# Expert stage in four parts of 4, 12, 12 and 4 rows, and the state-space triangles of a sequence scaled in one row

### What does this kernel compute?

```python
def _moe(x, w_router, wg, wu, wd):
    B, S, E = x.shape
    xf = x.reshape(-1, E)
    logits = xf @ w_router
    probs = jax.nn.softmax(logits, axis=-1)
    topw, topi = jax.lax.top_k(probs, TOP_K)
    topw = topw / jnp.sum(topw, axis=-1, keepdims=True)
    combine = jnp.sum(jax.nn.one_hot(topi, NUM_EXPERTS, dtype=xf.dtype) * topw[..., None], axis=1)
    g = jax.nn.silu(jnp.einsum('td,xdh->txh', xf, wg))
    u = jnp.einsum('td,xdh->txh', xf, wu)
    eo = jnp.einsum('txh,xhd->txd', g * u, wd)
    out = jnp.einsum('txd,tx->td', eo, combine)
    return out.reshape(B, S, E)
...
h = x + _attention(_rmsnorm(x, g1), wq, wk, wv, wo)
y = h + _moe(_rmsnorm(h, g2), w_router, wg, wu, wd)
```

### What does the change do?

The tokens of the expert stage are cut into four parts of 4, 12, 12 and 4 rows, with 15, 31, 31 and 15 tiles, 92 in all. Parts one and two are routed ahead of the tile loop. The routing of parts three and four and the adding of `h` to `x` become generators, from which VectorE takes three pieces in each turn of the tile loop; the exponentials and the counts for these parts are issued by ScalarE and TensorE in fixed turns of the loop. The gathered results have 16 places, as before, and rows are added in the loop from turn 48 on. Twelve of the 32 rows are normalized by ScalarE instead of VectorE, and twenty instead of sixteen by GpSimd. In the state-space stage VectorE scales the triangles of all four tiles of a sequence ahead of its first tile, into four buffers instead of two. The body of `route` is otherwise the same instructions over fewer rows, with the division by the sum of the exponentials moved ahead of the counts.

```diff
-SLOT_TILES = SEQS * TILES + 8 - 1
+PART_ROWS = (4, 12, 12, 4)
+PART_TILES = tuple(2 * n + 8 - 1 for n in PART_ROWS)
...
-    ROWS, HALVES, PICKS = SEQS * TILES, 2, 2
-    HALF = ROWS // HALVES
-    PART = SLOT_TILES
-    TOTAL = HALVES * PART
+    ROWS, PICKS, PLACES = SEQS * TILES, 2, 16
+    FIRST_ROW = [sum(PART_ROWS[:n]) for n in range(len(PART_ROWS) + 1)]
+    FIRST_TILE = [sum(PART_TILES[:n]) for n in range(len(PART_TILES) + 1)]
+    MOST_ROWS, MOST_TILES = max(PART_ROWS), max(PART_TILES)
+    TOTAL = sum(PART_TILES)
+
+    GROUPS_OF = ((0, 1), (1, 4), (4, 8))
+
+    EARLY_SEQS = 5
     DEPTH, AHEAD = 6, 4
+
+    EXPONENTIALS, COUNTS = {3: 2, 18: 3}, {4: 2, 19: 3}
+    part_of_row = lambda row: next(n for n, _ in enumerate(PART_ROWS) if row < FIRST_ROW[n + 1])
+    part_of_tile = lambda i: next(n for n, _ in enumerate(PART_ROWS) if i < FIRST_TILE[n + 1])
...
+                def take_logits(group):
+                    first, last = GROUPS_OF[group]
+                    dve.wait_ge(logits_done, last)
+                    nc.vector.tensor_copy(logits[:, first * TILES:last * TILES, :],
+                                          p_logits[group][:, 0:(last - first) * TILES * EXPERTS].rearrange("p (t e) -> p t e", e=EXPERTS)).then_inc(logits_taken, 1)
+                    dve.wait_ge(logits_taken, group + 1)
...
+                take_logits(0)
+                for _ in route(0):
+                    pass
+                take_logits(1)
+                for _ in route(1):
+                    pass
+                take_logits(2)
+
+                def rest():
+                    for part in range(2, len(PART_ROWS)):
+                        yield from route(part)
+                    step.end()
+                    for s in range(SEQS):
+                        rows = slice(s * TILES, (s + 1) * TILES)
+                        nc.vector.tensor_tensor(k.x[:, rows, :], k.x[:, rows, :], k.h[:, rows, :], ALU.add).then_inc(h_added, 1)
+                        for _ in range(3):
+                            yield
...
+                when = [max(48, FIRST_TILE[part_of_row(row) + 1] + 7) + 4 * (row - FIRST_ROW[part_of_row(row)]) // 3 for row in range(ROWS)]
+                others, row = rest(), 0
...
                     if i >= 2:
                         take_result(i - 2)
-                    ready = i - PART - 6
-                    if ready >= 0 and ready % 2 == 0 and ready // 2 < HALF:
-                        add_picked(ready // 2)
-                for row in range(HALF, ROWS):
+                    for _ in range(3):
+                        next(others, None)
+                    while row < ROWS and when[row] <= i:
+                        add_picked(row)
+                        row += 1
+                for row in range(row, ROWS):
                     add_picked(row)
                 dve.wait_ge(second_added, ROWS)
...
-                for row in range(HALF):
+                for row in range(EARLY_SEQS * TILES):
...
-                pool.wait_ge(k.slots_cleared, 32)
-                for half in range(HALVES):
-                    pool.wait_ge(slot_ready, half + 1)
-                    if half == 0:
-                        pool.wait_ge(hr_ready, HALF // TILES)
-                    else:
-                        pool.wait_ge(later_hr_ready, HALF // TILES)
-                    for row in range(half * HALF, (half + 1) * HALF):
+                pool.wait_ge(k.slots_cleared, 16 * len(PART_ROWS))
+                for part in range(len(PART_ROWS)):
+                    pool.wait_ge(slot_ready, part + 1)
+                    pool.wait_ge(hr_ready, min(EARLY_SEQS, -(-FIRST_ROW[part + 1] // TILES)))
+                    if FIRST_ROW[part + 1] > EARLY_SEQS * TILES:
+                        pool.wait_ge(later_hr_ready, -(-FIRST_ROW[part + 1] // TILES) - EARLY_SEQS)
+                    for row in range(FIRST_ROW[part], FIRST_ROW[part + 1]):
                         for n in range(PICKS):
                             at = bass.IndirectOffsetOnAxis(ap=slot[:, n, row:row + 1], axis=0)
-                            nc.gpsimd.indirect_dma_start(out=rows_in[half][:, :], out_offset=at, in_=hr[:, row, :], in_offset=None).then_inc(sent[half], 16)
-                for half in range(HALVES):
+                            nc.gpsimd.indirect_dma_start(out=rows_in[part][:, :], out_offset=at, in_=hr[:, row, :], in_offset=None).then_inc(sent[part], 16)
+                for part in range(len(PART_ROWS)):
                     for n in range(DEPTH):
-                        pool.wait_ge(stored[n], last_store(half, n) * 16)
-                    for row in range(half * HALF, (half + 1) * HALF):
-                        if half > 0:
-                            pool.wait_ge(second_added, row - HALF + 1)
+                        pool.wait_ge(stored[n], last_store(part, n) * 16)
+                    for row in range(FIRST_ROW[part], FIRST_ROW[part + 1]):
+                        if row >= PLACES:
+                            pool.wait_ge(second_added, row - PLACES + 1)
                         for n in range(PICKS):
                             at = bass.IndirectOffsetOnAxis(ap=slot[:, n, row:row + 1], axis=0)
-                            nc.gpsimd.indirect_dma_start(out=picked[:, n, row % HALF, :], out_offset=None, in_=rows_out[half][:, :], in_offset=at).then_inc(fetched[row % HALF], 16)
-                for n in range(HALF):
-                    pool.wait_ge(fetched[n], (used + 1) * HALVES * PICKS * 16)
+                            nc.gpsimd.indirect_dma_start(out=picked[:, n, row % PLACES, :], out_offset=None, in_=rows_out[part][:, :],
+                                                         in_offset=at).then_inc(fetched[row % PLACES], 16)
...
-                exponentials(0)
+                    if s == 0:
+                        act.wait_ge(norm.vector_step, norm.steps_after[1])
+                        for row in range(EARLY_SEQS * TILES, ROWS):
+                            ins = nc.scalar.activation(hr[:, row, :], k.h[:, row, :], ACT.Identity, scale=norm.rstd[0][:, row:row + 1], bias=k.const(0.0))
+                            if row % TILES == TILES - 1:
+                                ins.then_inc(later_hr_ready, 1)
+                    if s == 1:
+                        exponentials(0)
                 exponentials(1)
...
-                def count_rows(half):
-                    pe.wait_ge(held_ready, half + 1)
-                    mm(p_count[half][:, 0:P], w("ones"), held[:, :], start=True, stop=True)
-                    mm(p_count[half][:, P:2 * P], w("causal"), held[:, :], start=True, stop=True).then_inc(counted, 1)
+                def count_rows(part):
+                    pe.wait_ge(held_ready, part + 1)
+                    if part > 0:
+                        pe.wait_ge(slot_ready, part)
+                    size = PART_ROWS[part] * EXPERTS
+                    mm(p_count[:, 0:size], w("ones"), held_[:, 0:size], start=True, stop=True)
+                    mm(p_count[:, P:P + size], w("causal"), held_[:, 0:size], start=True, stop=True).then_inc(counted, 1)
...
                 turn_rows(0)
-                for s in range(SEQS):
+                route_rows(0)
+                turn_rows(1)
+                for s in range(1, SEQS):
+                    if s == 2:
+                        count_rows(0)
                     if s + 1 < SEQS:
                         turn_rows(s + 1)
                     route_rows(s)
-                    if s == 5:
-                        count_rows(0)
                 count_rows(1)
...
-        after_da, seg = sb("after_da", [P, 2, H, P]), sb("seg", [P, 2, H, P])
+        after_da, seg = sb("after_da", [P, TILES, H, P]), sb("seg", [P, 2, H, P])
...
                         if c == 0:
                             dve.wait_ge(da_ready, s + 1)
-                        for h in range(H):
-                            last = nc.vector.tensor_scalar(after_da[:, b, h, :], w("after"), da[:, c, h:h + 1], None, ALU.mult)
-                        last.then_inc(after_ready, 1)
+                            for at in range(TILES):
+                                for h in range(H):
+                                    last = nc.vector.tensor_scalar(after_da[:, at, h, :], w("after"), da[:, at, h:h + 1], None, ALU.mult)
+                                last.then_inc(after_ready, 1)
...
-                            last = mm(p_seg[:, h * P:(h + 1) * P], after_da[:, c % 2, h, :], w("causal"), start=True, stop=True)
+                            last = mm(p_seg[:, h * P:(h + 1) * P], after_da[:, c, h, :], w("causal"), start=True, stop=True)
```

More of the change, by code:

```diff
@@ L1849, in expert_stage, with last_store, tile_rows @@
         h_added, first_added, second_added = sem("h_added"), sem("first_added"), sem("second_added")
-        p_t, p_logits, p_count = k.banks[0:2], k.banks[2:4], k.banks[4:6]
+        p_t, p_logits, p_count = k.banks[0:2], k.banks[2:5], k.banks[5]
```

(100 more changed lines are left out.)

71 lines of the change are left out of this document (34 added, 37 removed).

### What did one profiled run look like?

One profiled execution on the slowest core, in us unless ns is written; L12 is line 12 of the kernel. 1 busy time (PEld: TensorE's weight loads), 2 busy tenths in 40 slices (PEclk: granted clock), 3 DMA queues, 4 the chain that ended last, 5 costly groups with the idle time before them and its releaser, 6 DMA issues. The chain is left out here.

```text
span 3572.2 us, 55927 instructions
## 1 busy us (share of the span) xinstructions
PE 2573.1 (72%) x18864; PEld 1495.5 (42%) x18864; DVE 2174.4 (61%) x6702; ACT 1458.4 (41%) x2217; POOL 730.9 (20%) x1102
## 2 busy tenths in 40 slices
PE   6876977775989999917777649456666377775592
PEld 2323645554634444402222338345556122223482
DVE  4345856667756666736777545376676466775453
ACT  2433533332545555414555436233333154553461
POOL 0000000000000000025554363300000355543633
PEclk9996989997999999957888679767787577886796
DMA  2000000000000000053233023100000133320232
GB/s 94 0 0 1 0 1 0 0 0 1 0 1 0 0 0 0 1 169 72 52 58 72 1 76 86 49 1 0 0 0 0 36 72 72 60 49 6 79 87 64
DMA packets 100760, 112.68 MB, mean 32 GB/s; under 512 B 13424, under 2 KB 92528, under 8 KB 98416
## 3 DMA queue, kind: packets, MB, share of 16 engines
q1 hardware_dynamic: 90352, 68.59, 7.0%
q10 hardware_dynamic: 2048, 25.17, 4.4%
q0 software_dynamic: 8192, 16.79, 1.6%
HBM read 58.98 MB, written 50.99 MB: 31 GB/s over the span
## 5 line engine op out<-in xcount | busy, mean ns | idle before, releaser
L1330 DVE CUSTOM_DVE_ANT_0 bank<-bank,late 128x512 f32<-128x512 f32 (+3 forms) x1024 | 473.2, 520 | 244.2 <-PE bank L1651 241.8
L1521 ACT ACTIVATE attn_weights<-bank 128x1024 f32<-128x1024 f32 (+1 forms) x384 | 338.7, 882 | 319.3 <-PE bank L1692 241.4
L1408 POOL TENSOR_SCALAR attn_xr<-x,attn_outer_mean_var,attn_outer_rstd 128x128 f32<-128x128 f32 x64 | 50.8, 796 | 1573.7 <-DVE attn_outer_rstd L293 1573.7
L1441 POOL TENSOR_SCALAR_AFFINE_SELECT attn_weights<-attn_weights 128x256 f32<-128x256 f32 x512 | 202.9, 409 | 367.5 <-ACT attn_weights L1521 363.9
L1692 PE MATMUL bank<-attn_stack 50*128 50x512 bf16 (+3 forms) x1024 | 153.7, 339 | 143.0 <-ACT attn_weights L1521 141.9
L1717 PE MATMUL bank<-attn_weights,attn_vals 128*32 128x512 f32 (+3 forms) x2048 | 235.0, 564 | 5.7 <-DVE attn_turned L1322 3.1
L1651 PE MATMUL bank<-attn_stack 48*128 48x512 bf16 (+3 forms) x1024 | 155.8, 346 | 100.4 <-DMA attn_stack<-attn_scratch 85.4
L1100 ACT ACTIVATE taylor_weights<-bank,consts 128x1024 f32<-128x1024 f32 (+1 forms) x192 | 176.2, 969 | 111.8 <-PE bank L1160 111.8
L1037 DVE SCALAR_TENSOR_TENSOR taylor_weights<-taylor_weights,early 128x1024 f32<-128x1024 f32 (+1 forms) x192 | 191.6, 1038 | 6.3 <-ACT taylor_weights L1100 2.5
L1050 DVE RECIPROCAL taylor_den<-taylor_den 128x512 f32<-128x512 f32 x32 | 107.3, 3353 | 124.7 <-ACT taylor_den L1106 124.7
L1961 DVE TENSOR_TENSOR moe_prod<-bank,moe_gate 128x384 f32<-128x384 f32 x156 | 87.0, 558 | 142.2 <-ACT moe_gate L2053 136.4
(11 more groups left out here) (441 smaller groups left out, 5892.7 us busy)
## 6 DMA issues: line engine op xcount, KB each, us to landing
attn_stack<-attn_scratch ACTq DMA_DIRECT2D x32, 768.0 KB
attn_scratch<-attn_parts SPq DMA_DIRECT2D x64, 192.0 KB, 2.8
moe_xin<-slot_rows_in SPq DMA_DIRECT2D x156, 64.0 KB, 2.0
slot_rows_out<-moe_result SPq DMA_DIRECT2D x156, 64.0 KB
attn_scratch<-attn_parts SPq DMA_DIRECT2D x64, 128.0 KB, 2.8
slot_rows_in<-zero SPq DMA_DIRECT2D x2, 2496.0 KB, 27.1
attn_scratch<-attn_parts SPq DMA_DIRECT2D x64, 64.0 KB, 2.4
attn_stack<-attn_max_rows SPq DMA_DIRECT2D x256, 2.0 KB
```

The costliest lines, as they stand in the source:

```text
L1330: last = nc.vector.tensor_tensor_reduce(rows[:, e, c:c + n], rows[:, e, c:c + n], w("attn_future")[:, 512 - n:512], -1.0, 3e38, ALU.add, A ...
L1441: last = nc.gpsimd.affine_select(own, own, [[0, 2], [1, P]], ALU.is_ge, 0.0, base=0, channel_multiplier=-1)
L1521: nc.scalar.activation(weights[:, p % SLOTS, :, FLAT[u]:FLAT[u] + USED[u]], p_score[:, :, 0:USED[u]], ACT.Exp, scale=SCALE).then_inc(weigh ...
```

### How long did it take before?

| | before |
|---|---|
| time, median of 3 runs | 3573.6 us |
| the profiled execution: its time, and its span | 3573.97 us, 3572.2 us |
| busy: TensorE, VectorE, ScalarE, GpSimd | 2573.1 us (72%), 2174.4 us (61%), 1458.4 us (41%), 730.9 us (20%) |
| scatters into slots (L2012, GpSimd) | 128, 123.7 us busy, mean 966 ns |
| gathers from slots (L2021, GpSimd) | 128, 121.4 us busy, mean 948 ns |
| loads of expert tiles | 156 of 64 KB, 2.0 us to landing |
| clearing of slots | 2 of 2496 KB, 27.1 us |

### What was predicted before the run?

It took waits between engines, not a full engine, as the bound: net 33 us per expert stage, twice, 66 us, plus 28 us in the state-space stage; 3573.6 - 94 gives 3480 us, 8 in 10 between 3450 and 3512.

### What happened to the run time?

New time over old: 0.9754, so faster.

The changed kernel took 3487.66 us (median of 4 runs, 3484.32 to 3494.48) against 3576.14 us before (4 runs, 3573.34 to 3580.51), a ratio of 0.9754 with a 95% interval of 0.9733 to 0.9775: 88.5 us less.

What follows compares the result with a forecast made beforehand.

Steps and rivals of the forecast that it cites:

- 30 us ahead of the first tile, and routing 7 us earlier: Each expert stage's start: 8 scatters instead of 32 take away 30 us; routing on one sequence of logits saves 7 us.
- 30 us less behind the last store: Each expert stage's end: 8 gathers instead of 32 in the last part, 24 x 1.25 = 30 us less.
- 14 more tiles at 2.2 us, and 3 us at the seam: Expert-stage cost: 92 tiles instead of 78, 31 us on TensorE's path; some 3 us after part one, awaiting part two's scatters.
- Routing of the later parts fits into VectorE's room: Expert tile loop: VectorE, busy 52.21 of 86 us, takes the later parts' routing in its idle time.
- the rival of 0.6 us a tile: Expert tile loop: VectorE's routing pieces hold each of 184 tiles by 0.6 us, 110 us, giving 3590 us; slower: 0.04.
- 28 us in the state-space stage, 3.5 us a sequence: State-space stage: scalings moved into VectorE's 2.75 us wait, later tiles losing 0.87 and most of 1.36 us; 8 sequences.

### Why was the prediction right, and which of its terms were off?

The forecast was 3480 us, 94 us less than before; 3487.66 us was measured, 88.5 us less. The mechanism was right, but that the sums lie within 6 us of each other is in part luck: the stages that the forecast counts gained 106.8 us in the profiles and not 94, and 18.9 us of longer stretches that it left out (8.3 us ahead of the first attention stage and 10.6 us in the two attention stages) took more than that surplus back.

The main cause of the gain is that GpSimd's indirect transfers, about 1.25 us each and one after the other, no longer stand alone at the two ends of each expert stage. Before, 32 scatters stood ahead of the first tile and 32 gathers behind the last store, while TensorE did almost nothing (in 43 us of the scatters it was busy 1.22 us); now 8 and 8 do, and the rest runs beside the tiles, where TensorE is busy 199.94 of 207.10 us. In the second expert stage the time from the first scatter to the first tile fell by 27.7 us, and that behind the last store by 29.5 us. Another 12.1 us came from a first scatter that starts earlier, as the first part needs less routing, and the 14 added tiles took 35.2 us back. In all, the two expert stages lost 36.2 and 34.0 us. Cutting the same tokens into four equal parts of 8 rows, which make as many tiles, gave back 11.3 us at the first tile (4.0 of them a later first scatter) and 9.4 us behind the last store, and the whole kernel took 3532.17 us. So the sizes of the first and the last part set the ends; no run took the earlier routing apart from the fewer scatters.

The second cause, 36.6 us, is the state-space stage: VectorE had waited 39.8 us in it for exponentials of triangles that TensorE could not make, since VectorE scaled them late. With this part of the change alone the stage took 422.1 instead of 457.0 us, 34.9 us less. Scaling the triangles only one tile ahead, which leaves two of the four scalings inside the tiles, already gave 25.5 us, and VectorE's wait fell to 15.0 us, as short as with all scalings in front (14.3). So most of the gain is the removed wait and not the moved work.

Term by term:

- "30 us ahead of the first tile, and routing 7 us earlier": right in sum, 39.8 us in the second stage for 37, wrong in the split. (The scatters of before start 1.27 us apart, not 1.23 us; 24 of them are 30 us either way.) The first scatter came 12.1 us earlier in the stage, and from there to the first tile it took 27.7 us less, not 30 (43.8 to 16.2 us). I had the scatters end last; in fact it is VectorE, which routes part two before it enters the loop: the scatters of part one are issued at 3238.83 and the first tile starts at 3244.95, right behind that routing.
- "30 us less behind the last store": 29.5 us.
- "14 more tiles at 2.2 us, and 3 us at the seam": 35.2 us for 34, so the size was right and the place was not. 92 tiles at the pace of before (171.89 us for 78) would take 202.7 us; the 4.4 us above that were forecast as a seam between parts, but in the kernel after they stand at two places where ScalarE loads tables for an exponential and back. With the exponentials of parts three and four left out, and so without these loads, the tiles took 205.90 instead of 207.10 us: the wait at the seam came in place of the first gap (down products 4.15 us apart instead of 2.1), and at the second VectorE still waited for ScalarE's result (3.41 us apart). The Trainium skill, page "ScalarE: Activation LUTs", section "What ACT_TABLE_LOAD costs", gives about 1.28 us for a load and nearly 1.4 us more for a drain, at every switch to another set; the trace agrees with the load (1.28 us), but shows no drain: the exponential starts 1.29 us after the start of its load, and the next load 0.03 us after the end of the exponential.
- "Routing of the later parts fits into VectorE's room", and the rival of 0.6 us a tile: it fits but for that second place, where VectorE's wait for the exponential holds the tiles by some 1.3 us a stage. Over all, a tile took 2.25 us (207.10 us for 92) against 2.20 before.
- "28 us in the state-space stage, 3.5 us a sequence": too small; 36.6 us, 4.6 us a sequence. The rows at hand had 0.87 + 1.36 us for each of three tiles, 6.7 us; I took about half of that and gave no row for the discount. About two thirds were measured, and 4.1 to 4.9 us a sequence in the four kernels with this code.
- Left out: clearing the slots before the first attention stage. I took it for work beside other work. 92 tiles instead of 78 in both slot buffers mean that the queue's issue of the clearing took 28.41 instead of 20.77 us, and the stage behind waits for it: 7.6 us. No run changed the clearing alone, but in the three kernels with 78 tiles its issue took 20.77 to 21.01 us, and in the four with 92 tiles 26.68 to 28.50 us.
- Not a term at all: the two attention stages, which the change does not touch, took 10.6 us more in the profile after. In seven kernels with the same attention code they took 469.6 to 485.6 us each, so a single profile can't place 10 us there. The four kernels with the new expert part took 946.2 to 958.8 us for both, the three others 946.3 to 950.7 us: whether the change costs something here stays open.

### What carries over to other kernels?

Where a slow serial issuer must run ahead of and behind a busy engine's loop, cut the work unevenly: small first and last parts, large ones between, and check that each part's loop covers the transfers of the next, the landing of the last one and the load behind it included. Here 15 tiles, 33 us, against 24 scatters, 30 us, were not quite enough: once two table loads ahead of that point were gone, the tiles of the second expert stage waited some 2 us there. The price is padding at every cut, here 14 tiles of 2.2 us, so it pays as long as the transfers taken off the two ends are worth more (57 us against 35 in the second expert stage). Before moving a producer, look for who waits for it: a scaling of 0.87 us held a wait of 1.2 us (39.8 us over 32 tiles) behind two other engines, and the wait was worth more than the scaling.

### What did the runs show that was not expected?

A stage of unchanged code scatters more than many changes are worth: the attention stages between 469.6 and 485.6 us, the changed state-space stage between 418.1 and 424.0 us in four kernels, while the second expert stage repeats to 0.9 us (297.7 us in three kernels, 263.7 and 262.8 us in two). With one profile of each kernel, scatter between executions and between kernels can't be told apart. A difference of a few microseconds is better read from the stage than from the kernel.

Taking out a cost that stood plainly on the chain of waits (four table loads, 5.1 us a stage) returned 1.2 and 2.7 us: at one of the two places another wait took over 19 us later in the stage, and at the other a second wait, of VectorE for ScalarE, stood beside the load.

In the block ahead of the first attention stage, queueing large clears is itself slow. SyncE's queue, before and then after:

```profile
1526.04 20.77 SPq L2620 DMA_DIRECT2D slot_rows_in<-zero  x2
```

```profile
1526.71 28.41 SPq L2713 DMA_DIRECT2D slot_rows_in<-zero  x4
```

The issue of two transfers of 2496 KB took 20.77 us, and that of four with 92 tiles in all took 28.41 us; the stages behind started at 1547.46 and 1555.77 us, less than a microsecond after it ended. With the state-space part alone, and so 78 tiles, the issue took 20.96 us; the first attention stage starts at 1552.9 us there because the issue itself began 5 us later, at 1531.33.
